# Softmax denominators divided in a 32 x 384 layout, one fold product per query chunk, and four changes of order

### Which function is being tuned?

```python
def _L1_conv_ref(x, Wq, bq, Wk, bk, Wv, bv):
    ...
    q = _conv1x1(x, Wq, bq).reshape(b, c, n)
    k = _conv1x1(x, Wk, bk).reshape(b, c, n)
    v = _conv1x1(x, Wv, bv).reshape(b, c, n)
    scores = jnp.einsum('bci,bcj->bij', q, k)
    attn = jax.nn.softmax(scores, axis=-1)
    out = jnp.einsum('bcj,bij->bci', v, attn)
    return out.reshape(b, c, h, w)
...
x = x + _L1_conv_ref(_gn(x), L1_conv_Wq, L1_conv_bq, ...)
```

### Which lines change?

- `fin` is folded by one 32-wide product of 384 columns straight into the channel rows, in place of six products to the queries and six back. The ones product for the sums now writes the row group of the image itself (`value_groups`), so that each of its 32 rows holds the denominators; VectorE takes the reciprocal of that 32 x 384 block in step 3 (`denominators`), and `finish` multiplies and then adds x.
- The last chunk's units run in steps 0 to 2 (4, 4, 2) instead of 0 to 3, and its `max_parts` in step 3 instead of 4.
- The last pair of weighted sums waits for each step by itself.
- In the first attention's end, weighted sums precede transposes for one step more.
- The three normalised input pieces are made before the three low parts.

```diff
@@ -73,8 +73,9 @@
 
 UNITS_AT, UNITS_AHEAD = [1, 4, 1, 4, 1, 4], 5
 PARTS_AT = 4
-
-COPY_AT, TOQ_AT, BACK_AT = 9, 3, 4
+LAST_UNITS_AT, LAST_PARTS_AT = [4, 4, 2, 0, 0, 0], 3
+
+COPY_AT, FOLD_AT, BACK_AT = 9, 3, 4
 K0, Q0, K1, Q1 = ([(b, w, c) for c in range(NCH)] for b in range(B) for w in range(2))
 PROJ = [*K0[:2], Q0[0], *K0[2:], *Q0[1:4], *K1[:2], Q0[4], K1[2], Q0[5], *K1[3:], *Q1]
 LOW_ON_DVE, IN_LEAD = 4, 10
...
@@ -211,7 +212,7 @@
         ex = put("ex", [P, EX, CH], F32, o); o += 4 * EX * CH
         es = put("es", [P, ES, CH], F32, o); o += 4 * ES * CH
         fin = put("fin", [P, CH], F32, o); o += 4 * CH
-        onorm = put("onorm", [P, IT, C], F32, o); o += 4 * IT * C
+        rden = put("rden", [B * C, CH], F32, o_r)
         res = put("res", [B * C, 2, CH], F32, o); o += 8 * CH
         assert o <= o_r
 
...
@@ -655,7 +655,7 @@
                     last.then_inc(S["scores"], 1)
                 if step in second:
                     second[step]()
-                if step <= NT:
+                if step <= NT + 1:
                     fold_tile(step)
                     patch_sums(step - PV_LAG)
                     transposes(step - TR_LAG)
...
@@ -737,24 +737,15 @@
                 mm(ps[:, unit_bank(k), 0:MAXU[u][1]], qst[b][0:96, CH * c + t:CH * (c + 1) + t - 2:IT], kst[b][0:96, MAXU[u][0]:MAXU[u][0] + MAXU[u][1]],
                    start=True, stop=True).then_inc(S["a_mm"], 1)
 
-            def sums_to_queries(n):
-
+            def fold_groups(n):
+
+                b = n // NCH
                 pe.wait_ge(S["o_copied"], n + 1)
                 if n:
                     pe.wait_ge(S["o_done"], n)
                 projected(first_slot(n + 1) if n < 4 else second_slot(min(n, 8)))
-                for t in range(IT):
-                    last = mm(ps[:, 2, CH + (C + 1) * t:CH + (C + 1) * (t + 1)], fin[:, P * t:P * t + P], wt("selo"),
-                              start=True, stop=True)
-                last.then_inc(S["ot_mm"], 1)
-
-            def sums_back(n):
-
-                b = n // NCH
-                pe.wait_ge(S["ot_norm"], n + 1)
-                for t in range(IT):
-                    last = mm(ps[C * b:C * b + C, 2, P * t:P * t + P], onorm[:, t], wt("ident"), start=True, stop=True)
-                last.then_inc(S["o_back"], 1)
+                mm(ps[C * b:C * b + C, 2, 0:CH], wt("fold")[:, C * b:C * b + C], fin[:], start=True, stop=True)\
+                    .then_inc(S["o_back"], 1)
 
             def scores(n, j):
 
...
@@ -770,23 +761,31 @@
                 mm(ps[:, 4 + k % 3, 0:CH], kst[b][:, P * j:P * j + P], qst[b][:, CH * c:CH * c + CH],
                    start=True, stop=True).then_inc(S["s_mm"], 1)
 
-            def weighted_sums(k):
-
-                n, s = divmod(k, STEPS)
-                pe.wait_ge(S["s_exp"], GROUP * (k + 2))
-                on_dve = sum(sum_on_dve(i) for i in range(k + 2))
+            def summed(steps):
+
+                pe.wait_ge(S["s_exp"], GROUP * steps)
+                on_dve = sum(sum_on_dve(i) for i in range(steps))
                 if on_dve:
                     pe.wait_ge(S["ex_sum_dve"], on_dve)
-                pe.wait_ge(S["ex_sum"], k + 2 - on_dve)
+                pe.wait_ge(S["ex_sum"], steps - on_dve)
+
+            def weighted_sums(k):
+
+                n, s = divmod(k, STEPS)
+                if k < NK - 2:
+                    summed(k + 2)
                 if k == 0:
                     pe.wait_ge(S["v_copied"], 3)
                 if s == 0 and n:
                     pe.wait_ge(S["o_copied"], n)
+                b = n // NCH
                 for h in range(2):
-                    for f in range(GROUP):
-                        mm(ps[32 * f:32 * f + 32, 7, 0:CH], vst[n // NCH][:, GROUP * (s + h) + f],
+                    if k == NK - 2:
+                        summed(k + h + 1)
+                    for f, g in enumerate(value_groups(b)):
+                        mm(ps[32 * g:32 * g + 32, 7, 0:CH], vst[n // NCH][:, GROUP * (s + h) + f],
                            ex[:, (GROUP * (k + h) + f) % EX], start=(s + h == 0), stop=(s + h == STEPS - 1))
-                    last = mm(ps[96:128, 7, 0:CH], wt("ones")[:, 0:C], es[:, (k + h) % ES], start=(s + h == 0),
+                    last = mm(ps[C * b:C * b + C, 7, 0:CH], wt("ones")[:, 0:C], es[:, (k + h) % ES], start=(s + h == 0),
                               stop=(s + h == STEPS - 1))
                 last.then_inc(S["o_mm"], 1)
 
...
@@ -844,10 +843,8 @@
                     k = STEPS * n + s - O_LAG
                     if k % 2 and 0 < k < NK:
                         weighted_sums(k - 1)
-                    if s == TOQ_AT and n >= 1:
-                        sums_to_queries(n - 1)
-                    if s == BACK_AT and n >= 1:
-                        sums_back(n - 1)
+                    if s == FOLD_AT and n >= 1:
+                        fold_groups(n - 1)
 
         @block.scalar
...
@@ -866,7 +863,8 @@
 
                 act.wait_ge(S["o_mm"], STEPS // 2 * (n + 1))
                 if n:
-                    act.wait_ge(S["ot_mm"], n)
+                    act.wait_ge(S["o_back"], n)
+                    act.wait_ge(S["o_den"], n)
                 nc.scalar.copy(fin[:], ps[:, 7, 0:CH]).then_inc(S["o_copied"], 1)
 
             def project(m):
...
@@ -1293,12 +1291,10 @@
                 V.tensor_tensor(gst1[B * C:P, r], g1[:, r], gst1[0:B * C, r].bitcast(F32), ALU.subtract)\
                     .then_inc(S["g1_low"], 1)
 
-            g_piece(0)
-            g_piece(1)
-            g_piece_low(0)
-            g_piece(2)
-            g_piece_low(1)
-            g_piece_low(2)
+            for f in range(3):
+                g_piece(f)
+            for f in range(3):
+                g_piece_low(f)
 
             def low_part(m):
 
...
@@ -1336,16 +1332,11 @@
                 add_up(v, e0, e1_)
                 V.tensor_tensor(v, v, e2_, ALU.add).then_inc(S["ex_sum_dve"], 1)
 
-            def means(n):
-
-                dve.wait_ge(S["ot_mm"], n + 1)
-                if n:
-                    dve.wait_ge(S["o_back"], n)
-                o = ps[:, 2, CH:CH + (C + 1) * IT].rearrange("p (t c) -> p t c", c=C + 1)
-                own(V.reciprocal(rz2, o[:, :, C]))
-                own.wait()
-                V.tensor_tensor(onorm[:], o[:, :, 0:C], rz2.rearrange("p (t o) -> p t o", o=1).to_broadcast([P, IT, C]),
-                                ALU.mult).then_inc(S["ot_norm"], 1)
+            def denominators(n):
+
+                b = n // NCH
+                dve.wait_ge(S["o_copied"], n + 1)
+                V.reciprocal(rden[C * b:C * b + C], fin[C * b:C * b + C]).then_inc(S["o_den"], 1)
 
             def finish(n):
 
...
@@ -1356,7 +1347,10 @@
                     dve.wait_ge(S["xbv_ready"], 1)
                 if n >= 2:
                     dve.wait_ge(S[f"out_done{n % 2}"], 16 * (n // 2))
-                V.tensor_tensor(res[r, n % 2], ps[r, 2, 0:CH], x1[r, CH * c:CH * c + CH], ALU.add).then_inc(S["o_done"], 1)
+                dve.wait_ge(S["o_den"], n + 1)
+                own(V.tensor_tensor(rden[r], ps[r, 2, 0:CH], rden[r], ALU.mult))
+                own.wait()
+                V.tensor_tensor(res[r, n % 2], rden[r], x1[r, CH * c:CH * c + CH], ALU.add).then_inc(S["o_done"], 1)
 
             for m in range(3):
                 low_part(m)
...
@@ -1369,22 +1363,23 @@
 
             for n in range(NCH * B + 1):
                 for p in range(STEPS):
-                    if p == PARTS_AT and n + 1 < NCH * B:
+                    if p == (LAST_PARTS_AT if n == NCH * B - 2 else PARTS_AT) and n + 1 < NCH * B:
                         max_parts(n + 1)
                     for unit in unit_range(n, p):
                         chunk_max(*divmod(unit, UNITS))
                     if 0 <= STEPS * n + p - 1 < NK and sum_on_dve(STEPS * n + p - 1):
                         add_exponentials(STEPS * n + p - 1)
-                    if p == TOQ_AT and n >= 1:
-                        means(n - 1)
+                    if p == FOLD_AT and n >= 1:
+                        denominators(n - 1)
                     if p == BACK_AT and n >= 1:
                         finish(n - 1)
 
 def unit_range(n, p):
 
-    first = UNITS * (n + 1) + sum(UNITS_AT[:p]) + UNITS_AHEAD
-    return range(first, min(first + UNITS_AT[p], UNITS * NCH * B))
+    steps = LAST_UNITS_AT if n == NCH * B - 2 else UNITS_AT
+    first = UNITS * (n + 1) + sum(steps[:p]) + UNITS_AHEAD
+    return range(first, min(first + steps[p], UNITS * NCH * B))
 
 def unit_place(n, i):
...
@@ -1438,6 +1433,11 @@
 def fin_bank(n):
 
     return 3 if n > HL and n % 2 else 7
+
+
+def value_groups(b):
+
+    return [g for g in range(GROUP + 1) if g != b]
 
 def norm_on_act(step):
...
@@ -1471,11 +1471,10 @@
 
     put("ident", slice(0, P), np.eye(P, dtype=np.float32))
     put("sel", slice(0, P), np.tile(np.eye(C, dtype=np.float32), (4, 1)))
-    c0 = COLS["selo"][0]
-    for k in range(GROUP):
-
```

(24 more changed lines are left out.)

### What does the profiler show before the change?

One profiled execution on the slowest core, in us unless ns is written; L12 is line 12 of the kernel. 1 busy time (PEld: TensorE's weight loads), 2 busy tenths in 40 slices (PEclk: granted clock), 3 DMA queues, 4 the chain that ended last, 5 costly groups with the idle time before them and its releaser, 6 DMA issues.

```text
span 405.7 us, 7142 instructions
## 1 busy us (share of the span) xinstructions
PE 366.8 (90%) x2414; PEld 279.2 (69%) x2414; DVE 300.2 (74%) x542; ACT 262.7 (65%) x603; POOL 250.5 (62%) x245
## 2 busy tenths in 40 slices
PE   3799997789899999879879999999999999999895
PEld 3687976789897888867447956666566666666542
DVE  4659358988888888879888677677678677768622
ACT  2564657689887788957265466766765665555561
POOL 4153374766667466662320388778778878888951
PEclk9699999999999999989999599999999999999999
DMA  5002510361010000000000000000000000000000
GB/s 145 0 2 31 87 51 0 86 83 43 11 35 19 25 27 25 29 0 2 2 0 0 0 3 2 7 7 0 6 6 7 0 8 6 2 6 7 7 1 10
DMA packets 6899, 7.97 MB, mean 20 GB/s; under 512 B 4240, under 2 KB 4880, under 8 KB 6704
## 3 DMA queue, kind: packets, MB, share of 16 engines
q1 hardware_dynamic: 6720, 7.39, 9.0%
q10 hardware_dynamic: 144, 0.14, 0.1%
HBM read 1.47 MB, written 0.59 MB: 5 GB/s over the span
## 4 chain that ended last, share of the span: by engine, by line
PE 60%; DVE 15%; ACT 9%; POOL 7%; issue 5%; DMA 2%; SPq 0%; DVEq 0%; ACTq 0%; POOLq 0%
PE ps L737 13%; PE ps L787 12%; PE ps L770 8%; PE ps L624 5%; PE ps L653 4%; PE ps L606 4%; POOL rsum L446 4%; POOL prob L421 3%; ACT yt L981 3%; DVE yb L1211 2%; PE ps L747 2%; DVE small L1250 2%; PE ps L756 2%; PE ps L589 2%; PE ps L705 2%
## 5 line engine op out<-in xcount | busy, mean ns | idle before, releaser
L1316 DVE TENSOR_REDUCE small<-ps 128x1 f32<-128x512 f32 (+1 forms) x180 | 107.3, 633 | 39.2 <-PE ps L737 36.7
L1052 ACT ACTIVATE ex<-ps 128x384 f32<-128x384 f32 x216 | 91.1, 492 | 58.2 <-PE ps L770 58.2
L466 POOL TENSOR_TENSOR es<-ex 128x384 f32<-128x384 f32 x69 | 69.5, 1007 | 42.7 <-PE ps L789 23.5
L469 POOL TENSOR_TENSOR es<-es,ex 128x384 f32<-128x384 f32 x69 | 69.5, 1007 | 5.4
L446 POOL TENSOR_TENSOR rsum<-rsum,prob 128x576 f32<-128x576 f32 x36 | 50.7, 1407 | 35.6 <-DVE rsum L1240 35.6
L737 PE MATMUL ps<-kst,qst 96*128 96x512 f32 (+1 forms) x180 | 70.0, 449 | 2.0 <-DVE qst L1309 1.2
L737 PEld LDWEIGHTS ps<-kst,qst 96*128 96x128 f32 x180 | 43.7, 256 | 25.2 <-DVE small L1316 21.2
L770 PE MATMUL ps<-qst,kst 98*128 98x384 f32 x216 | 54.9, 358 | 1.8 <-DMA qst<-small 1.6
L787 PE MATMUL ps<-ex,vst 128*32 128x384 f32 x432 | 53.7, 492 | 0.8 <-issue 0.8
L789 PE MATMUL ps<-es,wts 128*32 128x384 f32 x144 | 53.2, 492 | 0.0
L606 PE MATMUL ps<-yb,gt 120*128 120x120 f32 (+2 forms) x360 | 48.7, 283 | 3.7 <-ACT gt L907 1.4
(11 more groups left out here) (145 smaller groups left out, 585.2 us busy)
## 6 DMA issues: line engine op xcount, KB each, us to landing
prob<-prob SPq DMA_DIRECT2D x12, 252.0 KB, 2.8
mrest<-mst SPq DMA_DIRECT2D x6, 144.0 KB, 5.7
mst<-mst SPq DMA_DIRECT2D x4, 192.0 KB, 4.6
x<-in_x SPq DMA_DIRECT2D x2, 288.0 KB, 4.2
out<-res SPq DMA_DIRECT2D x12, 48.0 KB, 1.5
wts<-in_w SPq DMA_DIRECT2D x1, 512.0 KB, 5.4
wh<-wl SPq DMA_DIRECT2D x4, 108.0 KB, 3.3
qst<-small SPq DMA_DIRECT2D x24, 1.5 KB, 2.0
```

Source lines behind the costliest of these rows:

```text
L466: own(nc.gpsimd.tensor_tensor(v, ex[:, k % EX], ex[:, (k + 1) % EX], ALU.add))
L469: nc.gpsimd.tensor_tensor(v, v, ex[:, (k + 2) % EX], ALU.add).then_inc(S["ex_sum"], 1)
L1052: A(ex[:, k % EX], ps[:, 4 + k % 3, 0:CH], ACT.Exp).then_inc(S["s_exp"], 1)
L1316: V.reduce_max(mx[:, n % 2, t, u:u + 1], ps[:, unit_bank(k), 0:MAXU[u][1]], AX.X).then_inc(S["a_max"], 1)
```

### How long did it take before?

| | us |
|---|---|
| median of 3 runs | 406.78 (406.43 to 408.18) |
| profiled execution / its span | 407.47 / 405.7 |
| TensorE, VectorE, GpSimd, ScalarE busy in the span | 366.8, 300.2, 250.5, 262.7 |
| 253 to 380 us (127): TensorE, VectorE, GpSimd busy | 125.6, 94.2, 105.1 |
| one pair of steps' weighted sums, 16 products | four groups of 0.32 |
| wait of TensorE for the last chunk's maxima, before 385.1 | 1.2 |
| VectorE's 32 x 384 add of x in `finish`, mean | 0.548 |
| end: `fin` copied at 400.74, result added at 403.63 | 2.89 |
| input pieces: VectorE's third piece starts, third ScalarE copy ends | 206.33, 207.88 |

### What happened to the run time?

Slower: a run takes 9.6% more time than it did.

| us | before | after |
|---|---|---|
| median | 407.38 (4 runs) | 446.21 (445.95 to 447.07, 4 runs) |
| ratio to before | | 1.0958 (interval 1.0925 to 1.099) |
| profiled execution / its span | 407.47 / 405.7 | 446.37 / 444.4 |
| issue of the maxima's DMA for chunk 2 / 10 / 11 (counted from 0) | 251.92 / 368.86 / 382.51 | 253.10 / 404.51 / 417.51 |
| mean period from chunk 2's to chunk 10's | 14.6 | 18.9 |

The periods are the differences of the starts of the two DMAs that carry a chunk's maxima: (368.86 - 251.92) / 8 = 14.6 and (404.51 - 253.10) / 8 = 18.9. Those eight periods hold 34.5 us of the 38.7 that the span grew. The rest is 1.2 ahead of them, where one reciprocal already stands before the first of these DMAs, -0.65 in the period between the last two, and 3.7 behind it.

The account below looks back on a forecast made before the run. VectorE, with a 3.3 us reciprocal, was taken to move the chunk boundaries: 406.8 + 28.5 (nine boundaries +27, end +1.5) - 4.3 of savings = 431, with VectorE's idle time 430 us, range 411 to 437.

Parts of the forecast that it names:

- nine boundaries at 3.0 us: Boundaries after chunks 1 to 9: each lands 3.0 us later with a 3.3 us reciprocal on VectorE, +27 in all.
- the late landing of the maxima's DMA: At a chunk boundary: the next chunk's first scores wait for this DMA, issued at 325.70, scores at 328.54.
- the wait for the maxima's DMA: Gap from 325.70 to 328.54 us, said to hold the removed products, so that TensorE would only wait longer.
- the fold's saving: On TensorE, about 1.0 us a chunk: 0.82 and 0.86 us of products go, two passes of 0.32 come; not kept.
- +1.5: Kernel's end: fin, reciprocal 3.3, multiply 0.55 and add 0.5, against 2.89 before.
- 0.65 + 1.2 + 0.7 = 2.55: Savings: 0.65 of the last products' wait, 1.2 at the last boundary with its early maxima, 0.7 at the input pieces.
- 27 less 0.7 for the input pieces: Nine boundaries after chunks 1 to 9, 3.0 us later each, +27; a saving of 0.7 at the input pieces.
- 1.5 - 3.6 = -2.1: End +1.5; savings of 0.65 at the last products, 1.2 and 0.9 at the last boundary, 0.85 in the last chunk.
- 0.9 at the last boundary: Second of two savings (1.2 and 0.9) at the last chunk boundary, whose maxima now come early.
- 0.85 in the last chunk: Saving of 0.85 us in the last chunk, among the savings of 4.3 in all.

### Why was the prediction wrong in size?

It said slower, by the reciprocal on VectorE, and gave 430 us (411 to 437) with 0.68 for slower. The direction and the first cause held; the time, 446.2, lies outside the range.

**The main cause.** The 32 x 384 reciprocal takes 2.54 us of VectorE in each chunk, and TensorE stalls behind it. With only the reciprocal turned into a copy the kernel took 408.0 us instead of 446.2. Of these 38 us, 15 to 18 are a second step of the same cause: the stall halves TensorE's clock. With TensorE kept busy through the stall by repeated products, and the reciprocal untouched, the kernel took 427.9 us. The mean time from one chunk to the next, over eight chunks of each trace, shows the steps:

| kernel | us a chunk |
|---|---|
| before | 14.6 |
| changed, with a copy for the reciprocal | 15.0 |
| changed, with TensorE kept busy through the stall | 17.1 |
| changed | 18.9 |

**The step that failed: nine boundaries at 3.0 us.** The forecast turned 3.0 us more work of VectorE into 3.0 us of time at each boundary between two chunks. The time from chunk to chunk grew by 4.3 us (14.6 to 18.9). After the stalls TensorE ran at 1.2 GHz for 3 to 7 us, 5.5 on average, in which its wholly busy time is worth half; the forecast had no term for that, and it measured 1.8 us a chunk (18.9 to 17.1). That the clock falls was already to be seen before: the granted clock was 0.50 from 224 to 232 us with TensorE wholly busy. That it would cost time here was to be expected, as TensorE was the busiest engine of the stretch (125.6 of 127 us). The Trainium skill, "TensorE: Matmul & The Clock Gate", "Part 1: The HAM clock gate (the "warmup" mystery)", has a clock of two states that recent activity releases. By that rule, the trace agrees: 0.50 and 1.00 are the levels between which the granted clock swings at the boundaries.

**Two errors that cancelled.** The 3.0 us themselves were near the truth by luck. VectorE's extra work a chunk was 3.1 us (2.54 + 0.54 + 1.03 for reciprocal, multiply and add, in place of 0.17 + 0.26 + 0.55), but made up otherwise than forecast: the reciprocal was put too high, and the multiply (0.54) and the longer add (1.03 for 0.55), which also stand at each boundary, were counted only at the end of the kernel.

**The reciprocal's price.** Estimated 3.3 us, bounds 0.5 and 4.0, from rows of three and one elements; measured 2.536, or 6.2 ns an element ((2536 - 154) / 383, against the row of one element). The multiply of the same width and 32 partitions has 1.1 ((0.542 - 0.12) / 384, the fixed 0.12 an assumption). So the slope read from the small rows had the right order and decided the direction. The Trainium skill, "VectorE: DVE Perf Modes", "First, the fixed hardware budget", has the reciprocal as an iterative divide with a repeat count of 8. Read as eight passes an element, which is an estimate from that page, it would cost 8 times the multiply; here it is nearer 6 times, and the measurement decides.

**Where the boundary was bound.** The forecast let the late landing of the maxima's DMA set the next chunk's start. The late DMA was real (maxima's start to issue 3.99 us before, 5.72 after; these numbers are of one boundary, where it landed at about 350.6 us), but the last wait was for a bank, until 350.81: reciprocal, multiply and add together stood ahead of step 5's maxima. With the reciprocal moved behind the maxima's parts, so that the DMA was early again and no work was removed, the kernel took 451.0 us. So the DMA was not what had to be mended.

**A row misread.** The forecast had all the products that the change removes run inside the wait for the maxima's DMA, 325.70 to 328.54 us. Half of them, the six transposing ones, run ahead of it:

```profile
322.80 0.86 PE L747 MATMUL ps<-wts,fin 128*128 128x33 f32 x6
```

Nothing came of it: with the reciprocal made cheap no time was gained by either half.

**The add.** It was taken as 0.5 us; it took 1.03 on average: 1.00 to 1.27 in ten chunks with GpSimd adding beside it, 0.66 in one that GpSimd overlapped in part, and 0.55 at the very end, where GpSimd had finished. It reads two SBUF tiles where before one operand lay in PSUM. The Trainium skill, "SBUF — State Buffer", "Who interferes with whom", says that a VectorE instruction with two SBUF inputs contends with a GpSimd instruction that reads SBUF, over a port pair that the two engines share. By that rule, the trace agrees: the multiply, with one operand in PSUM, stayed at 0.53 to 0.55. No run here took the add's second SBUF operand away, so its share of the loss is open. With the copy for the reciprocal it took 0.75 on average, so up to 0.3 us a chunk of the 38 us can be the add's, beside what it costs within the 2.5 us by which that kernel lies above the one with the changes of order alone.

**What was right.** The direction was, and that the fold's saving is not kept: with a copy for the reciprocal, TensorE waited 6.6 us for banks, and from chunk to chunk it took 15.0 us against 14.6 before. The end (copied `fin` to the last sum) took 442.32 - 438.49 = 3.8 us against 2.9: +0.9 where +1.5 was said, for the reciprocal was cheaper. The changes of order saved 2.0 us alone, where the forecast had 0.65 + 1.2 + 0.7 = 2.55 for them; but the two waits behind 0.65 and 1.2 went away in the trace without the stretch from chunk 2 to the end becoming shorter (154.0 us against 153.8), so of this sum only the total is near.

**The ledger of the traced executions.** By the DMA for chunk 10, which has nine reciprocals before it, the kernel was 35.7 us late (404.51 - 368.86), where the forecast had 27 less 0.7 for the input pieces. Behind that DMA 3.1 more were lost (38.7 - 35.65), where the forecast had 1.5 - 3.6 = -2.1. Of the 35.7 us, 1.2 stand ahead of the DMA for chunk 2. That DMA already has a reciprocal before it, and at the boundary near 350 us the reciprocal put the issue 5.72 - 3.99 = 1.7 us later; so the lead-in itself lost nothing against before, though the granted clock was 0.66 from 208 to 226 us against 0.88. Behind the last DMA it is 26.9 us to the end where it was 23.2; but 2.7 of these 3.7 us are there with the changes of order alone (25.9), as they issue that DMA earlier. Against the orders alone the last stretch lost 1.0 us, and the period before it 1.9 (13.0 against 11.1), so that the forecast's savings of 0.9 at the last boundary and 0.85 in the last chunk are not to be seen. No run undid a single one of the changes of order.

### What carries over to other kernels?

Price a reciprocal by elements in a partition, not by partitions: 3 columns on 128 partitions cost 0.17 us and 384 columns on 32 partitions 2.54, for the same 384 denominators. A layout that saves products on TensorE can lose it all on the engine that divides. And where TensorE sets the time, count a stall at its length plus what the stretch at half clock behind it costs: here a reciprocal in place of a copy, 1.9 us more of VectorE a chunk, lengthened the chunk by 3.9; repeated products in the stall, which change no result, gave 1.8 of them back.

### What did the runs show of the hardware?

- The reciprocal: 2536 ns for 384 elements (2529 to 2543 in 12 executions), 154 ns for one, 174 for three.
- With stalls of 0.7 and 1.7 us and 0.6 us of work between them the granted clock fell from 1.00 to 0.50 inside the second stall; it was back at 1.00 some 6 us later, with TensorE wholly busy all that time. With a copy for the reciprocal a single wait of 0.7 to 0.8 us at each of nine boundaries left the clock at 1.00 eight times, and once it fell to 0.50 for some 6 us. So a stall's length alone does not tell here whether the clock falls.
- VectorE's 32 x 384 add of two SBUF tiles: 0.55 us with GpSimd idle, up to 1.27 with GpSimd adding exponentials; the multiply with one operand in PSUM stayed at 0.53 to 0.55.
